# Adjacency times state by seven block products instead of eight, in a two-layer graph network on one core

## What was changed

In turns 1 to 23 the product of state and adjacency, seen as 2 x 2 blocks by 2 x 2 blocks, is formed from seven block products with sums (Winograd's form): S1 = A21 + A22, S2 = S1 - A11, S3 = A21 - A11 (the sign put into T3), S4 = A12 - S2 on the state's side, T1 to T4 on the adjacency's. VectorE makes T1 to T4 once, ahead of turn 0, into the space of the adjacency's low part. In every turn it makes S1 to S4 from the fresh rows, and adds the products: U2, U3, C22, C21 and C12 are five additions of a PSUM bank to a [128, 512] tile. ScalarE copies the first product out of PSUM, and rounds seven parts of the state instead of four; VectorE forms seven low parts instead of four. A product is 8 matmuls. U3's first quarter is moved in front of the last product, and U3's other three in front of W3. ScalarE takes over the scaling of the norms from VectorE (two [128, 512] units in a turn with units, a result of [128, 2048] in a turn that ends a graph). The second half of the state's transposition moves from the end of a turn into the next one, behind two of the additions, or behind all of them where a graph ends. The first, U2, stands at the end of the turn before.

In the attention part, the test for entries beyond the high part becomes a test for entries other than 0 and 1: VectorE forms (a - 1) * a for each of 8 tiles of [128, 1024], where it took a maximum of the tile's low bits, and ScalarE sums the absolute values. Buffers that are no longer needed make room. The sections of the diff that matter:

```diff
+        def bit_sum(t):
+            act.wait_ge(bits_ready, t + 1)
+            nc.scalar.activation(bit_products[t % 2], bit_products[t % 2], ACT.Abs,
+                                 accum_out=rest_bits[:, t:t + 1]).then_inc(bits_summed, 1)
...
+        def bit_product(t):
+            if t < 2:
+                for g in range(2):
+                    dve.wait_ge(stored[g], 32)
+                    dve.wait_ge(x1_turned_ready, 4)
+            else:
+                dve.wait_ge(bits_summed, t - 1)
+            nc.vector.scalar_tensor_tensor(out=bit_products[t % 2], in0=adj_rows[:, t, :], scalar=1.0, in1=adj_rows[:, t, :],
+                                           op0=ALU.subtract, op1=ALU.mult).then_inc(bits_ready, 1)
         def operands(it):
...
+            def seven_products(n):
+                def multiply(which, bank, fresh_bank):
+                    l, r = which.split()
+                    for m in range(GROUP):
+                        for part, v in ((h_hi, 0), (h_lo, 1)):
+                            last = nc.tensor.matmul(lower[bank][:, :], left(part, v, l)[:, m, :], right(r)[:, m, :],
+                                                    start=(fresh_bank and m == 0 and part is h_hi),
+                                                    stop=(m == GROUP - 1 and part is h_lo), skip_group_check=True)
+                    last.then_inc(product_done, 1)
+                pe.wait_ge(h_lo_ready, part_ready_at(n - 1, "A11"))
+                pe.wait_ge(cand_ready, 4 * n - 4 + 1)
+                multiply("A11 B11", 0, True)
+                pe.wait_ge(cand_ready, 4 * n - 4 + 2)
+                pe.wait_ge(mixes_ready, 4)
+                pe.wait_ge(h_lo_ready, part_ready_at(n - 1, "S2"))
+                multiply("S2 T2", 1, True)
+                pe.wait_ge(cand_ready, 4 * n - 4 + 3)
+                multiply("S1 T1", 2, True)
+                pe.wait_ge(first_kept, n)
+                multiply("A12 B21", 0, False)
+                pe.wait_ge(sum_ready, summed(n, "U2"))
+                multiply("S3 T3", 1, False)
+                pe.wait_ge(cand_ready, 4 * n - 4 + 4)
+                multiply("A22 T4", 3, True)
+                own_part(n, 0)
+                pe.wait_ge(h_lo_ready, part_ready_at(n - 1, "S4"))
+                pe.wait_ge(sum_ready, summed(n, "C22"))
+                multiply("S4 B22", 2, False)
...
+            def own_part(n, q):
+                c, o = divmod(q, KC)
+                if isinstance(n, int) and n == 0:
+                    pe.wait_ge(shared.mixed_ready, NT * BATCHES)
+                else:
+                    pe.wait_ge(r_ready, 4 * n - 4 + q + 1)
+                pe.wait_ge(hT_lo_ready, 4 * n + 2 * c + 2)
+                gate(upper[q][:, :], weights(U3, o, hT_hi, hT_lo, half(c)), True, False)
+            def update(n, begun):
+                for q in range(begun, 4):
+                    own_part(n, q)
+                for c in range(HALVES):
+                    pe.wait_ge(aT_lo_ready, 4 * n + 3 + c)
+                    for o in range(KC):
+                        gate(upper[2 * c + o][:, :], weights(W3, o, aT_hi, aT_lo, half(c)), False, True).then_inc(z_done, 1)
             def reset_gate(n, c):
...
+                        neighbours(c)
+                    update(n, 0)
+                elif with_rest:
+                    all_products(n)
+                    update(n, 0)
+                else:
+                    seven_products(n)
+                    update(n, 1)
                 reset_gate(n, 0)
                 candidate_neighbours(0)
...
+        def keep_first(n):
+            act.wait_ge(product_done, product(n, "A11 B11"))
+            nc.scalar.activation(first_product, lower[0][:, :], ACT.Copy).then_inc(first_kept, 1)
+        def first_hi(n):
+            act.wait_ge(product_done, product(n, "A12 B21"))
+            nc.scalar.activation(aT_hi[:, 0, half(0)], lower[0][:, :], ACT.Copy).then_inc(aT_hi_ready, 1)
+        def sum_high(n, which):
+            act.wait_ge(sum_ready, summed(n, which))
+            f, c = int(which[1]) - 1, int(which[2]) - 1
+            nc.scalar.activation(aT_hi[:, f, half(c)], partial[which], ACT.Copy).then_inc(aT_hi_ready, 1)
+        def rows_hi(n, inner, coming):
+            if n:
+                act.wait_ge(product_done, product(n, SEVEN[-1]))
+            else:
+                act.wait_ge(adj_done, 4)
+            if inner:
+                act.wait_ge(back_loaded, 256 * n)
+            else:
+                act.wait_ge(rows_loaded, 16 * (coming + 1))
+            for which in PLAIN:
+                nc.scalar.activation(laid(left(h_hi, 0, which), inner), fresh(which, inner), ACT.Copy).then_inc(h_hi_ready, 1)
+        def combined_hi(n, inner, parts, b):
+            if b is not None:
+                act.wait_ge(y_ready, 4 * b + 4)
+            for which in parts:
+                act.wait_ge(combined, len(COMBINED) * n + COMBINED.index(which) + 1)
...
+        def unit_scale(b, q):
+            act.wait_ge(x1_shift_ready, unit(b, q) + 1)
+            for t in range(2):
+                at = 2 * q + t
+                last = nc.scalar.activation(unit_x[q % 2][:, t, :], unit_m[q % 2][:, t, :], ACT.Identity,
+                                            bias=x1_shift[:, at:at + 1], scale=x1_rstd[:, at:at + 1])
+            last.then_inc(x1_ready, 1)
...
+            def part(stage, i):
+                if units:
+                    stage(*units[i])
+            if n == 0:
+                neighbours_hi(n, 0)
                 act.wait_ge(hT_loaded[0], 128)
                 for c in range(HALVES):
                     next_state_hi(n, 0, c)
-            for b, q in units:
-                elu_exp(b, q)
-            neighbours_hi(n, 1)
-            if inner:
-                state_hi(n)
-            elif not last:
-                rows_hi(n, coming)
+                neighbours_hi(n, 1)
+            else:
+                part(elu_exp, 0)
+                first_hi(n)
+                sum_high(n, "C22")
+                part(elu_exp, 1)
+                sum_high(n, "C21")
+                sum_high(n, "C12")
+            if not last:
+                rows_hi(n, inner, coming)
+            part(unit_scale, 0)
             update(n, 0)
+            if not last:
+                combined_hi(n, inner, ("S1", "S3"), b)
             if inner:
                 act.wait_ge(hT_ready, 4 * n)
             elif not last:
@@ -1325,14 +1523,23 @@
             if not last:
                 next_state_hi(n, s, 0)
             update(n, 1)
+            if not last:
+                combined_hi(n, inner, ("S2", "S4"), b)
             reset_gate(n, 0)
             reset_parts(n, 0)
+            if not last:
+                next_state_hi(n, s, 1)
+            part(unit_scale, 1)
+            if b is not None:
+                result_scale(b, range(GROUP))
             reset_gate(n, 1)
+            if b is not None:
+                result_scale(b, range(GROUP, NT))
             candidate(n, 0)
             reset_parts(n, 1)
             candidate(n, 1)
             if not last:
-                next_state_hi(n, s, 1)
+                keep_first(n + 1)
         turn(0, 0)
...
+        def add_first(n):
+            dve.wait_ge(first_kept, n)
+            dve.wait_ge(product_done, product(n, "S2 T2"))
+            nc.vector.tensor_tensor(partial["U2"], lower[1][:, :], first_product, ALU.add).then_inc(sum_ready, 1)
+        def add_third(n):
+            dve.wait_ge(product_done, product(n, "S3 T3"))
+            nc.vector.tensor_tensor(partial["U3"], lower[1][:, :], first_product, ALU.add).then_inc(sum_ready, 1)
+        def add_product(n, which, bank, to, done):
+            dve.wait_ge(product_done, product(n, done))
+            dve.wait_ge(sum_ready, summed(n, to))
+            nc.vector.tensor_tensor(partial[which], lower[bank][:, :], partial[to], ALU.add).then_inc(sum_ready, 1)
+        def first_lo(n):
+            dve.wait_ge(aT_hi_ready, 4 * n + 1)
+            dve.wait_ge(sum_ready, summed(n, "U3"))
+            nc.vector.tensor_tensor(aT_lo[:, 0, half(0)], lower[0][:, :], f32(aT_hi[:, 0, half(0)]),
+                                    ALU.subtract).then_inc(aT_lo_ready, 1)
+        def sum_low(n, which):
+            f, c = int(which[1]) - 1, int(which[2]) - 1
+            dve.wait_ge(aT_hi_ready, 4 * n + ("C22", "C21", "C12").index(which) + 2)
+            nc.vector.tensor_tensor(aT_lo[:, f, half(c)], partial[which], f32(aT_hi[:, f, half(c)]),
+                                    ALU.subtract).then_inc(aT_lo_ready, 1)
+        def parts_lo(n, inner, parts):
+            for which in parts:
+                dve.wait_ge(h_hi_ready, part_ready_at(n, which))
+                nc.vector.tensor_tensor(laid(left(h_lo, 1, which), inner), fresh(which, inner),
+                                        f32(laid(left(h_hi, 0, which), inner)), ALU.subtract).then_inc(h_lo_ready, 1)
+        def combine(n, inner):
```

(137 more changed lines are left out.)

125 lines of the change are left out of this document (73 added, 52 removed).

## The computation

```python
x = layernorm(x + attention(x, W, a, beta, adj))        # per graph [1024, 256]
h = x
for _ in range(3):
    a_in = adj @ h                                      # [1024, 1024] @ [1024, 256]; a_out is the same product
    z = sigmoid(W3 [a_in, a_in] + b3 + U3 h + c3)
    r = sigmoid(W4 [a_in, a_in] + b4 + U3 h + c3)
    hv = tanh(W5 [a_in, a_in] + b5 + U5 (r * h) + c5)
    h = (1 - z) * h + z * hv
out = layernorm(x + h)
```

## Baseline

| what | value |
|---|---|
| median of 3 runs | 1441.34 us (1441.04 to 1443.04) |
| profiled execution | 1443.46 us, span 1441.7 us |
| granted TensorE clock | 0.993 of full speed |
| TensorE matmul busy | 1400.0 us, 97%, 7249 instructions |
| VectorE busy | 1047.8 us, 73%, 2087 instructions |
| ScalarE busy | 715.4 us, 50%, 1124 instructions |

### One profiled run, no edit

One profiled execution on the slowest core, in us unless ns is written; L12 is line 12 of the kernel. 1 busy time (PEld: TensorE's weight loads), 2 busy tenths in 40 slices (PEclk: granted clock), 3 DMA queues, 4 the chain that ended last, 5 costly groups with the idle time before them and its releaser, 6 DMA issues.

```text
span 1441.7 us, 19541 instructions
## 1 busy us (share of the span) xinstructions
PE 1400.0 (97%) x7249; PEld 1173.6 (81%) x7249; DVE 1047.8 (73%) x2087; ACT 715.4 (50%) x1124; POOL 46.5 (3%) x45
## 2 busy tenths in 40 slices
PE   7999999999899999999999999999999999999995
PEld 6998899998778777778777778777778777778774
DVE  5799998889647776667776667786666776544666
ACT  5988677877444444433443444343444333443322
POOL 0000000000000000000000000000000000000000
PEclk9999999999999999999999999999999999999998
DMA  6022111111333223343413232433224252001222
GB/s 219 30 88 89 58 46 59 59 45 60 103 73 88 66 59 79 97 118 81 133 49 81 70 106 71 134 97 80 73 74 117 59 146 59 17 13 30 59 55 63
DMA packets 110271, 111.94 MB, mean 78 GB/s; under 512 B 35936, under 2 KB 98144, under 8 KB 108256
## 3 DMA queue, kind: packets, MB, share of 16 engines
q1 hardware_dynamic: 109248, 109.88, 27.0%
q10 hardware_dynamic: 928, 0.79, 0.2%
HBM read 55.06 MB, written 31.46 MB: 60 GB/s over the span
## 4 chain that ended last, share of the span: by engine, by line
PE 86%; DVE 9%; issue 2%; ACT 2%; POOL 0%; POOLq 0%; DVEq 0%; ACTq 0%
PE upper L1140 28%; PE lower L1122 25%; PE lower L1140 18%; PE upper L396 7%; PE upper L353 3%; PE lower L363 2%; DVE logits L615 2%; DVE logits L609 2%; DVE pT_lo L603 1%; ACT logits L486 1%; PE lower L374 1%; PE lower L448 1%; DVE adjT_hi L592 0%; ACT pT_hi L502 0%; PE upper L334 0%
## 5 line engine op out<-in xcount | busy, mean ns | idle before, releaser
L1122 PE MATMUL lower<-adjT_hi,state_hi 128*128 128x512 f32 x768 | 302.7, 394 | 1.8 <-issue 1.8
L1122 PE MATMUL lower<-adjT_hi,state_lo 128*128 128x512 f32 x768 | 302.7, 394 | 0.0
L1415 DVE SCALAR_TENSOR_TENSOR reset<-reset,adj_rows 128x512 f32<-128x512 f32 x96 | 66.4, 692 | 168.6 <-ACT reset L1277 168.6
L1122 PEld LDWEIGHTS lower<-adjT_hi,state_hi 128*128 128x128 f32 x768 | 143.6, 187 | 37.5 <-issue 2.0
L1122 PEld LDWEIGHTS lower<-adjT_hi,state_lo 128*128 128x128 f32 x768 | 143.6, 187 | 35.5
L1241 ACT ACTIVATE aT_hi<-lower 128x512 fp32r<-128x512 f32 x96 | 57.1, 595 | 209.6 <-PE lower L1122 209.6
L1140 PE MATMUL upper<-aT_lo,gate_hi 128*128 128x512 f32 x384 | 151.8, 395 | 0.0
L1140 PE MATMUL upper<-aT_hi,gate_hi 128*128 128x512 f32 x384 | 151.7, 395 | 0.0
L1140 PE MATMUL upper<-aT_hi,gate_lo 128*128 128x512 f32 x384 | 151.7, 395 | 0.0
L1296 ACT ACTIVATE cand<-lower,bias 128x512 f32<-128x512 f32 x96 | 66.1, 689 | 137.8 <-DVE adj_rows L1434 103.7
L1267 ACT ACTIVATE adj_rows<-upper,bias 128x512 f32<-128x512 f32 x96 | 66.1, 688 | 133.1 <-PE upper L1140 130.4
(11 more groups left out here) (147 smaller groups left out, 3182.7 us busy)
## 6 DMA issues: line engine op xcount, KB each, us to landing
state_rows<-late_rows SPq DMA_DIRECT2D x256, 64.0 KB, 2.0
state_rows<-x_rows SPq DMA_DIRECT2D x8, 1024.0 KB, 7.1
adj_rows<-x_turned_rows SPq DMA_DIRECT2D x64, 128.0 KB, 3.4
x_in<-in_x_dram SPq DMA_DIRECT2D x7, 1024.0 KB, 5.6
x_rows<-x_rows SPq DMA_DIRECT2D x7, 1024.0 KB, 6.6
adj_rows<-late_rows SPq DMA_DIRECT2D x112, 64.0 KB, 2.0
out_dram<-x_rows SPq DMA_DIRECT2D x7, 1024.0 KB, 4.5
mixed_rows<-mixed SPq DMA_DIRECT2D x12, 512.0 KB, 2.6
```

The source lines that it names most:

```text
L1122: last = nc.tensor.matmul(lower[q][:, :], w, m, start=(i == 0), stop=(i == len(prods) - 1))
L1415: nc.vector.scalar_tensor_tensor(out=reset[:, o, :], in0=reset[:, o, :], scalar=1.0, in1=hT[s][:, o, half(c)], op0=ALU.add, op1=ALU.mult). ...
```

## A guess before measuring

TensorE, never resting through the 24 turns, was taken as the bound. 43 us saved, less 6 for turns with units, 14 for turns ending a graph and 3 ahead of turn 0, gave 20 us: 1421 us, range 1399 to 1446.

## On the chip

New time over old: 1.0171, so slower.

The changed kernel takes 1466.5 us (median of 4 runs, 1463.96 to 1470.17), the kernel before 1442.19 us (median of 4): the ratio is 1.0171, 95% interval 1.0157 to 1.0185. It is 24 us slower, where 20 us faster was forecast. The profiled execution took 1463.96 us, with a span of 1462.2 us, 20.5 us more than the span before.

The account below looks back on a forecast made before the run.

Parts of the forecast that it names:

- The gain from the products: TensorE's adjacency: 8 of 64 matmuls fewer in 23 turns, 184 x 0.235 = 43 us, all on the path.
- The 6 us given back for the 12 turns with units: Turns with units: little room left on VectorE, 0.5 us lost in each of 12, 6 us.
- The 14 us given back for the 7 turns that end a graph: Turns ending a graph: residual and norm come behind the late transposition, 2 us lost in each of 7, 14 us.
- A mean of 7.0 us of idle time a turn ahead of the reset gate: VectorE waits 168.6 us for the reset gate's tanh, 7.0 us a turn, taken as room for added operations.
- The work that moves to ScalarE: Work leaving VectorE in the turns, subtracted from its added 7.5 us a turn; no size given.
- VectorE's added 7.5 us a turn: VectorE in each turn: twelve added 128x512 operations at 0.62 us, 7.5 us, less what moves to ScalarE.
- What stands ahead of turn 0: Before turn 0: adjacency sums, 10 us mostly under its matmuls, and ScalarE's added pass over test tiles; 3 us counted.
- The forecast's rival, by which the kernel would be slower: VectorE's long list delays the reset gate's low parts 2.5 us in each of 23 turns: 1459 us; slower 0.17.

Follow-up runs that it names:

- the last step: Second half of the next state's low part put behind U2 in turns ending a graph, against the kernel with early transposition and late scaling: 1419.22 us.

## Afterwards

### Why the prediction was wrong

**The main cause.** The change makes 13 of 23 turns 1.92 us shorter, and the turns that end a graph about 7 us longer, since it moves the second half of the state's transposition in them 9.9 us later, behind all sums and low parts. One DMA queue brings the state back and then loads the next graph's, so both are issued 9.9 us later, and ScalarE stands for them ahead of the tanh that TensorE needs. With that transposition alone put where the other turns have it, the kernel took 1437.9 us instead of 1466.5 (0.9972 of the kernel before). The second cause is the scaling of the result, which moved from VectorE to ScalarE and stands there ahead of the last reset gate's high parts: with it alone put behind them the kernel took 1449.4 us (one run), and with both moves 1423.7 us (0.9869). Together the two moves take off 42.8 of the 45.5 us between the 1421 us that were forecast and the time that was measured. Before the tanh ScalarE waits first for the residual, which needs the state brought back, and then 2.08 us for the next graph's state (in turn 11, where TensorE stands 2.02 us). No run took these two waits apart, as one with the next graph's state issued first would have done.

**The gain from the products was right.** Eight matmuls fewer in 23 turns were counted as 43 us. Ordinary turns went from 43.02 to 41.10 us, and 23 x 1.92 is 44 us.

**The 6 us given back for the 12 turns with units were too much.** The forecast had VectorE short of room in them by 0.5 us each. The ten that do not stand right behind a turn that ends a graph lost nothing: VectorE is busy 36.4 of 41.0 us there, and TensorE never waits.

**The 14 us given back for the 7 turns that end a graph were the step that failed.** The forecast had 2 us lost in each, and those turns and the ones behind them fell short of the saving by about 63 us (6 x 1.92 + 42.9 in the first six, 3 x 1.92 - 0.3 in the three behind them, 1.92 + 1.0 in the last). The forecast named the late transposition and took it for a delay of the residual and the norm on VectorE. It did not follow the transposition's output through the queue to the second transfer behind it, nor ScalarE's list to the tanh behind that. A mean of 7.0 us of idle time a turn ahead of the reset gate said nothing about this: the chain ran through a DMA queue and ScalarE, and VectorE had no more to do in a turn of 48 us (33.7 us busy) than in one of 41.

**The work that moves to ScalarE was taken as a gain without its price.** The forecast took it off VectorE's added 7.5 us a turn and counted nothing for it on ScalarE. ScalarE was busy 50% of the span before, but the eight scalings of 0.59 us came to stand in its list ahead of what the last candidate product needs.

**What stands ahead of turn 0 was small, as forecast.** Against 3 us counted, turn 0 begins 1.5 us later in the trace of the changed kernel, and 1.4 to 4.8 us later in six traces of kernels that are the same up to there.

**The forecast's rival, by which the kernel would be slower, had the wrong cause.** It had the length of VectorE's list cost 2.5 us in each of 23 turns, 1459 us. The measured 1466.5 us lie near that by coincidence, as the loss is in under half of the turns. Reordering with the same work took 47 us off (1419.2 us with the transposition early, the scaling late, and one half of the next state's low part behind the next turn's first sum). That the length has a share in what is left is not shown: the last step was expected to take 14 us and took 4.5, and another wait for VectorE grew from 3.2 to 4.7 us in all.

**Part of the loss is the clock, which the forecast had left out.** The granted clock was 0.93 in a turn of 50 us that ends a graph and 1.00 in the same turn before. In the lower stretches, which came behind waits of 2 to 3 us, matmuls start 0.425 us apart instead of 0.233, 1.5 us lost in each; the trace has 11 of them in the turns, up to 17 us. None is left in turns 1 to 22 of the profiled execution (1415.8 us) of the kernel that took 1419.2 us.

What stays open: the fastest kernel of these, the one that took 1419.2 us, is still some 20 us above what 1.92 us in each of 23 turns would give (1442 - 44 + 1.5 = 1400 us). In its trace (span 1414.0 us, of the fastest of its four executions) the nine turns that end a graph or stand behind one, from 5 to 19, are 13.6 us in all over 41.10 us each, with waits of up to 1.2 us for the reset gate and 0.8 us for the first sum, and turn 0 begins at 394.0 us instead of 391.0. Whether these waits are the order of VectorE's list or its length was not tried further.

### What to carry to other kernels

Count room by kind of turn, not by the mean over all: the loss was 7 us in each of a quarter of the turns, under an average that showed 7 us of room everywhere. When an operation is moved later, follow its output through every in-order list behind it, the DMA queue's too: a transfer that waits holds up the next ones in its queue, as here by 9.9 us, and the engine that waits for those holds up work that has nothing to do with either. Work handed to a half-idle engine is free only behind the last thing in its list that the bottleneck waits for.

### What the runs showed of the hardware

With the transposition early and the scaling late, one wait of 2.0 us of TensorE, in turns in which it otherwise worked nearly without a pause, was followed by the clock's lower level in four of six cases. In the profiled execution of the fastest kernel, with waits of up to 1.2 us, the clock stayed at the full level from turn 1 to turn 22. At the lower level starts are 0.425 us apart, at the full one 0.233. The Trainium skill, in the section "Wait — 56ns, not 53.3ns?" of "TensorE: Matmul & The Clock Gate", states 426.7 ns for 512 columns at 1.2 GHz and 215.7 ns at 2.4 GHz. The trace agrees with the first; at full clock this kernel's matmuls, each with a weight load of its own, are 17 ns slower than the second.
